# Two row panels interleaved at the start of the third pass

## What was changed

- The first two row panels of pass 3 are interleaved: four pieces (columns 2048 to 4095) of panel 0, the same four of panel 1, then the other four of panel 0 and of panel 1 (`PAIR3`). They are written out in `first()`; the loop (`panel_loop3`) covers panels 3 to 6.
- Pass 2 goes through the node panels in the order 7, 1, 3, 5, 0, 2, 4, 6.
- x1 is loaded straight into `x1l` and split there, and no longer through ring slots 4 and 5. Its second half is loaded and split in the last panel of pass 2, and so is the first quarter of x2; the second quarter of x2 is also loaded there.
- The turned slots are ring slots 4 and 5 in place of 6 and 7. The scratch for counting moves to slot 6.
- Pass 1 counts in six slots of a panel in place of five; pass 3 counts in panels 3 and 5 in place of 1, 3 and 5.
- Around the change of pass, GpSimd's order of factors, affine steps and x2 splits changes, and the factors of the last layer norm of the second graph layer are made by VectorE.

```diff
@@ -52,7 +52,7 @@
 QUADS = P // SQ
 SPLIT = 6
 WHOLE = SLOTS - SPLIT
-NODES2 = (7, 0, 1, 2, 3, 5, 4, 6)
+NODES2 = (7, 1, 3, 5, 0, 2, 4, 6)
 ORDER2 = tuple((0, q) for q in range(7)) + tuple((1, q) for q in range(6)) + ((0, 7), (1, 6)) + \
...
@@ -62,18 +62,21 @@
-X_ORDER = (2, 3, 1, 0)
-PIECES = (4, 5, 6, 7, 2, 3, 0, 1)
+X_ORDER = (3, 2, 0, 1)
+STAGED_AT = (5, 6, 7, 8)
+PIECES = (6, 7, 4, 5, 0, 1, 2, 3)
+PAIR3 = tuple((p, k) for p in range(2) for k in PIECES[:4]) + tuple((p, k) for p in range(2) for k in PIECES[4:])
+TURNED_AT = 4
-SEEN1 = (0, 2, 4, 6, 7)
+SEEN1 = (0, 1, 2, 4, 6, 7)
-SEEN3_PANELS = (1, 3, 5)
+SEEN3_PANELS = (3, 5)
...
+def panel_loop3(eng, steps, per_panel, first, body):
+
+    first()
+    before = steps.n if steps else 0
+    assert not steps or steps.base == 0
+    with eng.Fori(0, 2) as pair:
+        for k in range(2):
+            if steps:
+                steps.enter(pair * (2 * per_panel) + (before + k * per_panel))
+            body(pair * 2 + (3 + k), 1 - k)
+            assert not steps or steps.n == per_panel, (steps.n, per_panel)
+    if steps:
+        steps.enter(before + 4 * per_panel)
+    body(PANELS - 1, (PANELS - 1) % 2)
...
                 if q == SPLIT - 1:
-                    load_rows_x(p - 1)
-            load_rows_x(PANELS - 1)
+                    sp_load_rows_x(sp, p - 1)
+                if (p, q) == (PANELS - 1, 0):
+                    sp_x2(sp, 0)
+                if (p, q) == (PANELS - 1, 2):
+                    sp_x1(sp, 1)
+                if (p, q) == (PANELS - 1, 6):
+                    sp_x2(sp, 1)
 
...
-            sp.wait_ge(self_used, min(2 * n + 3, PANELS))
+            sp.wait_ge(self_used, STAGED_AT[n])
...
-            if k == 1:
-                ring_free(sp, PANELS - 1, ROW_SLOTS)
-                ring_free(sp, PANELS - 1, ROW_SLOTS + 1)
-            sp.wait_ge(x1_stored, 16 * (PANELS + 1 - 2 * k))
+            sp.wait_ge(x1_stored, 16 * (PANELS + 1 - 4 * k))
+            half = slice(2 * QC * k, 2 * QC * (k + 1))
             for a in range(QUADS):
-                dst = quadrant(ring[:, ROW_SLOTS + k, :], a).rearrange("p (t d) -> p t d", d=D)
-                sp.dma_start(dst, x1_squares[a, :, 2 * QC * k:2 * QC * (k + 1), :]).then_inc(x1_in[k], 16)
+                sp.dma_start(quadrant(x1l[:, half, :].bitcast(FP32), a), x1_squares[a, :, half, :]).then_inc(x1_in[k], 16)
...
+            def first():
+                for n, (p, k) in enumerate(PAIR3):
+                    if n < ROW_SLOTS:
+                        ring_free(sp, PANELS - 1, n)
+                    else:
+                        sp.wait_ge(turned, n + 1 - ROW_SLOTS)
+                    load_rows(n, p, k)
+                    if n == 1:
+                        sp_load_rows_x(sp, PANELS - 1)
+                    if n == 3:
+                        sp_x2(sp, 2)
+                    if n == 6:
+                        sp_x2(sp, 3)
+                    if n == 9:
+                        sp_x1(sp, 0)
+                        load_base(0, 0)
+                        load_base(1, 1)
+                panel(2, 0)
...
@@ -1110,6 +1122,12 @@
                         norm_b(2)
                     if p >= 5 and h == 11:
                         norm_b(p - 2)
+                    if (p, h) == (6, 9):
+                        act_x2(act, 0)
+                    if (p, h) == (7, 5):
+                        act_x1(act, 0)
+                    if (p, h) == (7, 7):
+                        act_x1(act, 1)
 
         def pool_factors2a(pool, steps, r):
             pool.wait_ge(stats2a, r + 1)
@@ -1135,15 +1153,15 @@
             pool_t1(pool, S1, steps1, PANELS - 1, 1)
             pool_factors2a(pool, steps, 0)
             for r in range(PANELS - 2):
+                if r == PANELS - 3:
+                    pool_x2(pool, 0)
                 pool_affine2(pool, steps, r)
                 pool_factors2b(pool, steps, r)
                 pool_factors2a(pool, steps, r + 1)
-            pool_x2(pool, 0)
             pool_x2(pool, 1)
             pool_affine2(pool, steps, PANELS - 2)
-            pool_factors2a(pool, steps, PANELS - 1)
+            pool_affine2(pool, steps, PANELS - 1)
             pool_factors2b(pool, steps, PANELS - 2)
-            pool_affine2(pool, steps, PANELS - 1)
             pool_factors2b(pool, steps, PANELS - 1)
             pool_x2(pool, 2)
             pool_x2(pool, 3)
...
+                    if (p, h) == (7, 9):
+                        dve_x1(dve, 0)
+                    if (p, h) == (7, 11):
+                        dve_x1(dve, 1)
...
-        def turned_slot(q):
-            return ring[:, SLOTS - 2 + q % 2, :]
+        def turned_slot(n):
+            return ring[:, TURNED_AT + n % 2, :]
...
+            def first():
+                for n, (p, k) in enumerate(PAIR3):
+                    if n in (0, 2, 8, 10):
+                        quarters = (0, 2, 8, 10).index(n) + 1
+                        pe.wait_ge(x2_lo, quarters)
+                    if n == 0:
+                        products(n, n, p, p, k, (1,))
+                        pe_turn_y(pe, PANELS - 1)
+                    if n in (0, 2, 8, 10):
+                        pe.wait_ge(x1_lo, quarters)
+                    products(n, n, p, p, k, (0,) if n == 0 else (0, 1))
+                    if 12 <= n < 15:
+                        mlp(0, n - 12)
+                    if n == 15:
+                        merge(0)
...
-        def x1_piece(k):
-
-            return ring[:, ROW_SLOTS + k // 2, (k % 2) * QC * D:(k % 2 + 1) * QC * D].rearrange("p (t d) -> p t d", d=D)
-
         def act_x1(act, n):
-            k = X_ORDER[n]
-            act.wait_ge(x1_in[k // 2], 16 * QUADS)
-            act.activation(x1h[:, QC * k:QC * k + QC, :], x1_piece(k), ACT.Copy).then_inc(x1_hi, 1)
+            part = quarter(X_ORDER[n])
+            act.wait_ge(x1_in[X_ORDER[n] // 2], 16 * QUADS)
+            act.activation(x1h[:, part, :], x1l[:, part, :].bitcast(FP32), ACT.Copy).then_inc(x1_hi, 1)
 
         def dve_x1(dve, n):
-            k = X_ORDER[n]
-            part = slice(QC * k, QC * k + QC)
+            part = quarter(X_ORDER[n])
             dve.wait_ge(x1_hi, n + 1)
-            dve.tensor_tensor(x1l[:, part, :], x1_piece(k), x1h[:, part, :].bitcast(FP32), ALU.subtract) \
-                .then_inc(x1_lo, 1)
-
-        def buffer_free(eng, p, q):
-
-            if isinstance(p, int) and p == 0 and q < 2:
+            dve.tensor_tensor(x1l[:, part, :], x1l[:, part, :].bitcast(FP32), x1h[:, part, :].bitcast(FP32),
+                              ALU.subtract).then_inc(x1_lo, 1)
...
             def copies(r, rp):
-                act.wait_ge(used3, r * SLOTS + SLOTS)
+                act.wait_ge(used3, 12 if isinstance(r, int) and r == 0 else r * SLOTS + SLOTS)
+                if isinstance(r, int) and r == 1:
...
+            def first():
+                act_x2(act, 1)
+                for n in range(len(PAIR3)):
+                    high_parts(n, n)
+                    if n == 0:
+                        norm_a(PANELS - 2)
+                    if n == 1:
+                        copy_y(PANELS - 1)
+                    if n == 3:
+                        act.wait_ge(stats2b, PANELS - 1)
+                        norm_a(PANELS - 1)
                         act_x2(act, 2)
-                    if not post and q == 1:
-                        norm_a(PANELS - 1)
+                    if n == 5:
                         norm_b(PANELS - 2)
-                        act_x1(act, 1)
+                    if n == 6:
+                        norm_b(PANELS - 1)
                         act_x2(act, 3)
-                    if not post and q == 2:
-                        norm_b(PANELS - 1)
-                    if not post and q == 5:
+                    if n == 7:
                         act_x1(act, 2)
                         act_x1(act, 3)
-                    if not post and q == 7:
-                        act.wait_ge(x1_stored, 16 * PANELS + 16)
-                    if post and q == 0:
+                    if n == 12:
+                        copies(0, 0)
+                    if n in (14, 15):
+                        relus(0, n - 14)
...
+                if isinstance(n, int) and n < 2:
+                    ring_free(dve, PANELS - 1, TURNED_AT + n)
...
+            def first():
+                turn_first(0)
+                for n in range(len(PAIR3)):
+                    if n + 1 < len(PAIR3):
+                        turn_first(n + 1)
+                    else:
+                        turn_panel(2, 0)
+                    low_parts(n, n)
+                    if n == 1:
+                        layer(PANELS - 1)
+                        dve.wait_ge(stats2a, PANELS)
+                        dve_factors(dve, steps2, factors2a, mv, ln)
+                    if n == 2:
+                        residual2(PANELS - 2)
+                    if n == 4:
+                        residual2(PANELS - 1)
+                    if n == 7:
```

(102 more changed lines are left out.)

98 lines of the change are left out of this document (40 added, 58 removed).

## What the kernel has to compute

```python
def _layer(h, M, W_in, b_in, W_out, b_out, W_self, b_self, gamma, beta):   # 4096 nodes
    A = M / (jnp.sum(M, axis=0, keepdims=True) + EPS)
    mask = A > THRESH
    W = jnp.where(mask, A, 0.0)
    T = h @ W_in + b_in
    weighted_sum = jnp.einsum('ji,jd->id', W, T)
...
    out = agg + (h @ W_self + b_self)      # then layer norm with gamma, beta
...
def _cxin_conv(x, a, eps, W, b):
    ax = a @ x
    h = ax + (1.0 + eps[0]) * ax
    for i in range(L):                     # L = 3
        h = jax.nn.relu(h @ W[i].T + b[i])
    return h
...
x = _layernorm(x + _L0_gnn_ref(x, adj, ...), axis=-1)      # _layer twice, relu after each; widths 256 and 128
x = _layernorm(x + _L1_gnn_ref(x, L1_gnn_x2, adj, adj, ...), axis=-1)   # _cxin_conv of x and of x2, joined, @ Wm.T + bm
```

## Baseline

| | before |
|---|---|
| median of 3 runs | 974.11 us (972.82 to 976.17) |
| the profiled execution | 974.5 us, span 972.7 us |
| PE busy | 923.2 us (95%) |
| DVE busy | 730.8 us (75%) |
| ACT busy | 564.2 us (58%) |
| POOL busy | 285.1 us (29%) |
| chain that ended last: PE, DVE, SPq, ACT, DMA | 79%, 5%, 4%, 4%, 3% |

### One profiled run, no edit

One profiled execution on the slowest core, in us unless ns is written; L12 is line 12 of the kernel. 1 busy time (PEld: TensorE's weight loads), 2 busy tenths in 40 slices (PEclk: granted clock), 3 DMA queues, 4 the chain that ended last, 5 costly groups with the idle time before them and its releaser, 6 DMA issues.

```text
span 972.7 us, 11334 instructions
## 1 busy us (share of the span) xinstructions
PE 923.2 (95%) x3457; PEld 626.6 (64%) x3457; DVE 730.8 (75%) x872; ACT 564.2 (58%) x626; POOL 285.1 (29%) x347
## 2 busy tenths in 40 slices
PE   7899999999998999899997699999999999999995
PEld 2355565565565777666664577777777787878782
DVE  3569878878879858767775886997689767987760
ACT  4665675675775455666663538743695349543432
POOL 0225336336235006555666701111012011201011
PEclk9899999999999999999998799999999999999998
DMA  9997677677612688999989999899788977898600
GB/s 307 366 379 247 228 241 243 226 236 249 224 45 75 222 311 310 379 348 331 334 285 219 212 210 213 173 192 179 152 167 177 215 148 151 173 204 177 126 12 15
DMA packets 233065, 211.66 MB, mean 218 GB/s; under 512 B 7384, under 2 KB 171244, under 8 KB 233020
## 3 DMA queue, kind: packets, MB, share of 16 engines
q1 hardware_dynamic: 224048, 205.55, 80.2%
q10 hardware_dynamic: 8492, 4.21, 1.7%
q0 software_dynamic: 480, 1.38, 0.4%
HBM read 206.91 MB, written 4.19 MB: 217 GB/s over the span
## 4 chain that ended last, share of the span: by engine, by line
PE 79%; DVE 5%; SPq 4%; ACT 4%; DMA 3%; issue 3%; POOL 2%; ACTq 0%; DVEq 0%; POOLq 0%
PE ps L633 21%; PE ps L1361 12%; PE ps L1355 11%; PE ps L1356 11%; PE ps L1296 4%; PE ps L1385 4%; PE ps L610 3%; PE ps L1287 2%; DVE ml L1234 2%; PE ps L1281 2%; PE ps L1280 2%; DMA ring<-in_adj_dram 2%; SPq L457 2%; PE ps L1392 1%; PE ps L596 1%
## 5 line engine op out<-in xcount | busy, mean ns | idle before, releaser
L633 PE MATMUL ps<-ring,xs 128*128 128x512 f32 x512 | 232.1, 606 | 10.8 <-DMA ring<-in_adj_dram 10.8
L1458 ACT ACTIVATE mh<-ring 128x2048 fp32r<-128x2048 f32 x64 | 122.7, 1918 | 147.5 <-PE ps L1361 131.1
L1558 DVE STREAM_TRANSPOSE ring<-ring 128x2048 f32<-128x2048 f32 x64 | 147.6, 2307 | 47.3 <-ACT ring L1467 36.1
L1565 DVE TENSOR_TENSOR ml<-ring,mh 128x2048 fp32r<-128x2048 f32 x64 | 148.3, 2317 | 41.1 <-ACT mh L1458 41.1
L633 PEld LDWEIGHTS ps<-ring,xs 128*128 128x128 f32 x512 | 96.9, 194 | 125.4 <-issue 112.1
L1234 DVE TENSOR_TENSOR ml<-ring,mh 128x1024 fp32r<-128x1024 f32 x96 | 123.4, 1335 | 38.1 <-ACT mh L1082 37.1
L905 DVE TENSOR_TENSOR acc<-acc,ring 128x2048 f32<-128x2048 f32 x48 | 135.6, 2825 | 17.2 <-DMA ring<-in_adj_dram 12.9
L721 POOL TENSOR_TENSOR ln<-mv,lnc 128x4 f32<-128x4 f32 x31 | 29.2, 943 | 363.5 <-DVE mv L787 363.5
L1082 ACT ACTIVATE mh<-ring 128x1024 fp32r<-128x1024 f32 x96 | 99.3, 1058 | 44.5 <-PE ps L1287 33.7
L1355 PE MATMUL ps<-mh,x1h 128*128 128x512 f32 x256 | 110.5, 432 | 5.8 <-DVE x1l L1439 5.8
L1355 PE MATMUL ps<-mh,vh 128*128 128x512 f32 x256 | 101.9, 398 | 4.5 <-ACT mh L1458 4.5
(11 more groups left out here) (177 smaller groups left out, 1360.3 us busy)
## 6 DMA issues: line engine op xcount, KB each, us to landing
ring<-in_adj_dram SPq DMA_DIRECT2D x119, 1024.0 KB, 6.7
ring<-in_adj_dram SPq DMA_DIRECT2D x260, 256.0 KB, 5.4
xp<-in_x_dram SPq DMA_DIRECT2D x16, 256.0 KB, 6.2
xs<-in_x_dram SPq DMA_DIRECT2D x8, 256.0 KB, 9.0
x_rows<-z ACTq DMA_DIRECT2D x8, 256.0 KB, 6.2
self<-in_L_gnn_x_dram SPq DMA_DIRECT2D x16, 128.0 KB, 3.9
ring<-x_rows SPq DMA_DIRECT2D x8, 256.0 KB, 6.4
xp<-x_rows SPq DMA_DIRECT2D x8, 256.0 KB, 6.7
```

Source lines behind the costliest of these rows:

```text
L633: last = pe.matmul(ps[:, par, :], xs[:, k, :], ring[:, q, b * PANEL:(b + 1) * PANEL], start=(k == 0), stop=(every_edge and k == CHUNKS - 1 ...
L1458: act.activation(pieces(mh, q), turned_slot(q), ACT.Copy).then_inc(hi3, 1)
L1558: dve.transpose(turned_slot(q).rearrange("p (t g c) -> p g t c", t=BLK, c=SQ), ring[:, q % ROW_SLOTS, :].rearrange("p (g t c) -> p g t c", ...
L1565: dve.tensor_tensor(pieces(ml, q), turned_slot(q), pieces(mh, q).bitcast(FP32), ALU.subtract).then_inc(lo3, 1)
```

## Measured

Change in run time: -0.61%.

| | before | after |
|---|---|---|
| median, 8 runs each | 974.56 us (971.68 to 976.17) | 967.92 us (964.40 to 972.39) |
| the profiled execution | 974.5 us, span 972.7 us | 967.5 us, span 965.7 us |
| PE busy | 923.2 us | 914.6 us |
| first matmul of pass 3 | 525.3 us | 528.3 us |
| ninth slot of pass 3 begins | 589.8 us | 587.0 us |

The ratio is 0.9939, with a 95% interval of 0.9917 to 0.9962: 0.6% faster. The lower part of the table says where to look. A "slot" is one piece of 512 x 512, 24 matmuls of 512 columns; both kernels have done eight when the ninth begins. Of the 7.0 us between the spans 2.8 are won ahead of the ninth slot and 4.2 behind it, where panels follow each other as before.

A forecast was written before the change was run, and what follows sets the result against it. TensorE was taken to set pass 3's pace, with only the entry stalling: -20.5 + 2 + 9 + 4 + 1 = about -5, and 0.5 more for one counted panel less, gave 968.5 us, range 957 to 978.

The forecast's parts named there:

- the entry was worth 5 us: Entry into pass 3: stalls removed, less what stays and new costs, sum to about -5 us.
- 20.5 us at stake: Entry into pass 3: TensorE idle 12.2 + 1.1 us, plus 7.2 us from low clock.
- less 2, 9, 4 and 1 for what stays: Remaining gaps 2, new gap 9, low clock 4, extra pass 1 counting and pass 2 x1 work 1 us.
- these gaps nearly gone, perhaps 2 us left: Entry into pass 3: early splits, free slots and eight first-half products leave TensorE perhaps 2 us of gaps.
- the ninth slot waits 9 us for x1's second half, ready near 577 us: Ninth product of pass 3: TensorE arrives at 568, x1 split and turned slot end near 577, about 9 us gap.
- the forecast's own rival: Factors, store and reload end 10 us later; TensorE stands some 19 us before ninth product: 979 us; chance of slower 0.21.
- 4 us of low clock: After the new gap before pass 3's ninth product: about 4 us lost to a low clock.
- 2 to 6 us for GpSimd's new order: Last two residuals' factors made one after the other behind the last affine step: store issued 2 to 6 us later.
- one counted panel less gives 0.5 us: Pass 3: counting in one panel less gives 0.5 us more gain.
- reckoned at 17.5 us: From issue of x1's last store to the end of the reloaded half's split: 17.5 us, as in the kernel before.

## Review

### Why the prediction was right in its number and wrong in its reason

The forecast was 968.5 us by a better entry into pass 3, the measured time 967.92 us. The sign and size are right, but the step that carried them, a gain of 5 us in the entry, failed, and a cause that was not in the forecast made up the difference. That the two numbers agree within 1 us is luck.

**The main cause is where the operands of TensorE's matmuls lie.** The kernel before, with nothing changed but one small constant allocated last, so that all tiles behind it lie 32 bytes lower, `mh`, `ml`, `x1h` and `x1l` among them (the plain matmuls of pass 3 read these and `vh`, `vl`, which stay), took 969.67 us against 972.89 us beside it (0.9965), and a slot of 24 matmuls 5.44 us in place of 5.56. The changed kernel with 32 unused bytes that give it the old addresses took 976.59 us against 974.07 us for the kernel before (1.0015, 0.9994 to 1.0036): with all of the new schedule and the old addresses nothing is gained. By itself the shift is thus worth 3.4 us in the old schedule, about half of the measured 6, and taking it away costs more than all of them. In the diff the shift is a by-product of `tiny` having 8 columns in place of 12, as four panels and not six have columns in it.

**Step: the entry was worth 5 us (20.5 us at stake, less 2, 9, 4 and 1 for what stays, which makes 4.5).** This is the step that failed. Of the 20.5 us at stake, 13.3 us of idle time became 11.95 in the profiled execution, and the low clock stayed too: by the timeline the first slot was 4.4 us and the sixth 1.9 us longer than 5.44 us with their gaps taken out, 6.3 us in place of 7.2. Only the ninth slot's start counts, and leaving out the run without pairing, it began at 586.1 to 590.5 us in the old schedule (five traces) and at 584.0 to 592.1 us in the new (five, one of them with the turned slots back in slots 6 and 7, one with the old addresses). The means are 588.6 and 588.7 us. The entry won nothing that these traces show, though with a spread of 4 and 8 us they could not show 2. The medians leave an estimate: of the 6 to 7 us between the kernels (ratios 0.9939, 0.9936 and 0.9929) the stretch from the ninth slot on has 4.2, so some 2 us were won ahead of it, with an interval of about 2 us to either side. In the old schedule the new addresses alone win about 0.5 us there (3.4 less 2.9).

**Step: "these gaps nearly gone, perhaps 2 us left" for the first eight slots.** They held 10.8 us of idle time (4.43, 2.57, 0.65, 3.12). The term missed the loads that the change puts into the last panel of pass 2, as far as the traces tell (no run took them out): with them issued between the matrix's own, the DMA engines have a share of 1.09 (before 0.96), and the first rows of pass 3 land at 523.9 us, when they had landed at 520.4. Pass 3's first matmul starts at 528.3 us, in the other traces of the new schedule at 526.2 to 534.1, in the old one at 523.3 to 527.9. That the changed kernel turns into slots 4 and 5, which come free early, cannot have moved this start in the trace: the rows were not there. With the turned slots back in 6 and 7 the kernel took 970.84 us, 3.4 more than the changed kernel beside it (967.41), with intervals that overlap; this stays open. The 3.12 us are VectorE held by the last residual, in its own list ahead of a slot's low part.

The granted clock fell to 0.76 over the stretch from 523.3 us, behind TensorE's 4.43 us of waiting and with 2.57 us more inside it: after the first gap matmuls started 0.43 us apart, at 1.2 GHz. The Trainium skill, "TensorE: Matmul & The Clock Gate", section "What's actually happening", has the clock at one of two rates, set by how busy the engine has just been; the trace agrees, with steps of 0.43 and 0.227 us.

**Step: the ninth slot waits 9 us for x1's second half, ready near 577 us.** The chain of norm, store, reload and split was 10 us later than that, as the forecast's own rival (a chain 10 us later, TensorE standing 19 us, 979 us) had it in its first half: the store issued at 573.8 us and not at 556 to 560, the split done at 585.1 and the turned slot's high part at 586.9. But TensorE came at 585.8 and not at 568, so the wait was 1.18 us and not 9: both came late, which makes the wait short and the start late. The ninth slot was reckoned to start at 577, with 4 us of low clock behind it, and started at 587.0.

The traces say where the chain lost its time. The forecast added 2 to 6 us for GpSimd's new order, and the rest of the chain did grow by about that: from VectorE's first step on the last panel of pass 2 to the issue of the last store the kernel before took 29.8 us and the changed one 33.5, in all five traces of the new schedule named above. What the forecast left out is that this first step starts at 540.3 us in place of 524.1, 16.3 us later. In the new lists ScalarE copies that panel (at 533.6 us in place of 522.7) only behind the high parts of pass 3's first two slots, which wait for the rows that land late, TensorE transposes it behind half of a slot, and VectorE comes to it behind two low parts, although TensorE had finished the panel at 523.9 us. The ninth slot starts 46.4 to 47.5 us behind that step in all five traces and waits 0.9 to 3.3 us for the chain, so the chain sets its start, and closing the early gaps of TensorE, with the chain as it was, would only have made it wait longer. No run moved the copy forward; that this would win the time back is not shown. From the store's issue to the end of the split, reckoned at 17.5 us, the chain took only 11.3.

**Pairing, by itself, is worth its place.** With panel 0 done whole before panel 1 and the rest of the change kept, the kernel took 991.26 us, 23.9 more than the changed kernel: TensorE then stands 26.6 us before the fifth slot, for the same chain. What pairing hides is in good part what the rest of the change makes later.

**Step: one counted panel less gives 0.5 us.** From the ninth slot to the end the kernel before took 382.9 us, with only the addresses changed 380.0, and the changed kernel 378.7: 2.9 us by the addresses and, at the new ones, 1.3 by the schedule. These 1.3 us are waits: 4.5 us in the old schedule at the new addresses, 3.2 in the changed kernel, 0.7 of the difference for the low parts of a counted slot, three times and two times 0.7 us. So a counted panel is worth 0.7 us there; at the old addresses these waits are absent in both schedules. With the waits taken out both took 375.5 us at the new addresses. At the old ones the new schedule is 1.6 us slower behind the ninth slot (384.5), of which 2.35 are that slot itself at a low clock.

So at the new addresses the new schedule is 2.5 to 3.5 us ahead of the old one (ratios 0.9929 to 0.9939 against 0.9965), at the old addresses not at all (1.0015). The addresses are worth 7.7 us in the new schedule (1.0015 over 0.9936) and 3.4 in the old. By the traces 5.8 and 2.9 of these lie behind the start of the ninth slot, and the difference there comes from the slow ninth slot (2.35 us) and from the waits that the new addresses bring back (2.4 us in the old schedule, 1.5 in the new), which make 3.3 us against 2.9. What the rest is stays open: it lies ahead of the ninth slot, which differs from execution to execution, and one trace of each is too little.

### What to carry to other kernels

When a matmul-bound kernel changes, compare the start-to-start time of its plain matmuls first, before any wait is read: a change of a tile's size far from TensorE can move its operands. Test such a suspicion both ways, by giving the old kernel the new addresses and the new kernel the old ones: an unused tile of 32 bytes moves all behind it up, and a small tile allocated last moves the others down. Where one stage ends in a chain that a later one waits for, the chain's first steps belong ahead of the next stage's work in every engine's list, or their delay has to be in the sum. Loads moved forward into a stretch whose DMA share is near 1 can take their time from the loads behind them; here the next stage's rows landed 3.5 us later though they were issued 5 us sooner.

### What the hardware showed that was not expected

**Matmul spacing depends on where the operands lie.** At a granted clock of 1.00, fp32r matmuls of 512 columns started 0.2267 us apart with `mh` 77,824 bytes (19 x 4096) above `vh`, and 0.2317, 0.2308 and 0.232 with 77,856, 77,888 and 77,952. In the kernel before, whose first slots do the two sides one after the other, the 12 matmuls of the x1 side, whose weights `x1h` lie 32,768 bytes (8 x 4096) above `mh`, took 2.73 us and the 12 of the x2 side 2.80 us; with only the addresses changed both took 2.72. These are starts of sides in the kernel before, x2, x1 and x2:

```profile
561.75 0.40 PE L1355 MATMUL ps<-mh,vh 128*128 128x512 f32 x1
...
564.55 0.39 PE L1355 MATMUL ps<-mh,x1h 128*128 128x512 f32 x1
...
567.28 0.39 PE L1355 MATMUL ps<-mh,vh 128*128 128x512 f32 x1
```

This fits a cost that hangs on the distance of the weights from the streamed operand and not on one operand's own alignment: with 96 bytes more all six start at multiples of 128 and are slow. It is an inference from four distances between `mh` and `vh` and one between `x1h` and `mh`, and it does not give the whole size: 2.73 and 2.80 make 5.53 us, and a slot whose sides alternate took 5.56; with 32 bytes more 2.73 and 2.75 stand against 5.54. Which distances are good was not tried further. That the addresses set the pace is shown both ways, why they do is not.

The Trainium skill, "TensorE: Matmul & The Clock Gate", section "Wait — 56ns, not 53.3ns?", has back-to-back matmuls of 512 columns 215.7 ns apart once warm. These traces show 226.7 to 232 ns. In "Step-by-step: what each phase is for" the same page has two independent read ports, so that loading weights takes nothing from the running matmul; by that the place of the weights against the streamed operand should not matter. Here a slot took 5.44 or 5.56 us by the addresses alone, and the measurement decides.

**A faster TensorE uncovers its suppliers.** With 5.44 us for a slot, the low part of a counted slot comes too late, which it did not at 5.56; in the timeline of the old schedule at the new addresses:

```profile
747.01 0.50 PE L1361 MATMUL ps<-ml,x1h 128*128 128x512 f32 x1 [0.71 <-DVE ml L1565]
```

This gap comes back in each counted panel (the low parts cost 2.1 us of waiting behind 600 us, 0.1 in the kernel before). All waits there rose from 2.1 to 4.5 us, which is 2.4 us of the reason why 0.12 us on each of 56 slots, 6.7 us, gave only 2.9; the other 1.4 stay open.
